# Recommender with attention pooling: the item's share of the first attention layer becomes an addition on VectorE instead of a third accumulating matmul

**Profiler page.** How to read it: one execution, slowest core, us unless ns; L and a number is a source line. 1 busy time by engine, 2 the same in 40 slices (tenths; PEclk the granted TensorE clock), 3 DMA queues, 4 the chain that set the end, 5 groups by cost and what they waited for, 6 DMA issues and landing times.

```text
span 606.5 us, 7699 instructions
## 1 busy us (share of the span) xinstructions
PE 471.1 (78%) x1642; PEld 245.9 (41%) x1643; DVE 372.1 (61%) x1033; ACT 181.9 (30%) x429; POOL 438.6 (72%) x460
## 2 busy tenths in 40 slices
PE   0058979959878689695989689795998779886993
PEld 0024445425444345442545245442554335433552
DVE  7665674555663457756577557755578457846652
ACT  2011522223322134242433134222343234332431
POOL 7777777777777777777777777777777777777700
PEclk9999995666895759997799759966699869995996
DMA  5711112411113111311112111311121111211210
GB/s 79 59 29 24 28 24 28 30 26 26 28 22 28 29 26 27 25 28 28 26 24 27 29 26 27 26 27 26 28 24 27 29 26 25 27 28 24 26 5 1
DMA packets 21062, 16.67 MB, mean 27 GB/s; under 512 B 13245, under 2 KB 13745, under 8 KB 21009
## 3 DMA queue, kind: packets, MB, share of 16 engines
q0 software_dynamic: 14272, 14.64, 18.3%
q1 hardware_dynamic: 6305, 1.56, 1.3%
q10 hardware_dynamic: 432, 0.01, 0.0%
HBM read 16.18 MB, written 0.00 MB: 27 GB/s over the span
## 4 chain that ended last, share of the span: by engine, by line
POOL 27%; PE 24%; issue 23%; DVE 17%; DMA 3%; ACT 3%; DVEq 2%; POOLq 1%; ACTq 0%; SPq 0%
POOL hist L439 24%; PE p_h L667 4%; PE p_h L693 4%; DVE pooled L1067 4%; PE p_h L698 4%; PE p_score L674 3%; PE p_h L700 3%; DMA hist<-in_L_rec_hist_W,index_head 3%; DVE weighted L1063 2%; PE p_T L686 2%; DVE top L933 2%; DVE unsorted L936 2%; POOL x_rows L425 2%; POOL x_slots L432 1%; DVE x_now L918 1%
## 5 line engine op out<-in xcount | busy, mean ns | idle before, releaser
L439 POOL DMA_INDIRECT hist<-in_L_rec_hist_W,index_head x430 | 418.0, 972 | 131.6 <-issue 128.9
L667 PE MATMUL p_h<-h,w 128*64 128x512 f32 x126 | 80.2, 723 | 38.7 <-ACT h L544 38.6
L700 PE MATMUL p_h<-productT,w_product 128*128 128x512 f32 x124 | 81.2, 743 | 21.8 <-DVE productT L1089 21.8
L674 PEld LDWEIGHTS p_score<-w,h 64*128 64x128 f32 x504 | 72.3, 214 | 46.4 <-issue 26.5
L1089 DVE TENSOR_TENSOR productT<-p_T,itemT 128x512 f32<-128x512 f32 x62 | 42.9, 691 | 66.2 <-ACT histT L539 54.7
L693 PE MATMUL p_h<-itemT,w_item 64*128 x124 | 81.3, 740 | 0.0
L1067 DVE TENSOR_REDUCE pooled<-weighted 128x65 f32<-128x585 f32 x63 | 75.6, 1199 | 9.2 <-DVE weighted L1063 0.2
L698 PE MATMUL p_h<-histT,w_hist 128*128 128x512 f32 x124 | 81.2, 741 | 0.0
L674 PE MATMUL p_score<-w,h 64*128 64x2 f32 x504 | 71.6, 261 | 1.0 <-ACT h L523 1.0
L686 PE MATMUL p_T<-identity,hist 128*128 128x128 f32 x248 | 47.6, 325 | 25.4 <-DMA hist<-in_L_rec_hist_W,index_head 16.0
L533 ACT ACTIVATE p_e<-unit_scores,neg_max 128x9 f32<-128x9 f32 x63 | 17.1, 271 | 152.8 <-DVE neg_max L1055 152.8
(11 more groups left out here) (153 smaller groups left out, 420.2 us busy)
## 6 DMA issues: line engine op xcount, KB each, us to landing
hist<-in_L_rec_hist_W,index_head POOLq DMA_INDIRECT x430, 2.5
history<-in_r_history_seq SPq DMA_DIRECT2D x1, 800.0 KB, 5.1
x_rows<-in_L_rec_user_W,ids_clamped POOLq DMA_INDIRECT x8
mw_lo<-in_L_rec_mW SPq DMA_DIRECT2D x1, 128.0 KB
x_slots<-in_L_rec_item_W,ids_clamped POOLq DMA_INDIRECT x8, 5.4
mw<-in_L_rec_mW SPq DMA_DIRECT2D x1, 128.0 KB
x_rows<-in_r_user_dense SPq DMA_DIRECT2D x1, 100.0 KB
mw_pool<-in_L_rec_mW SPq DMA_DIRECT2D x1, 64.0 KB
```

Source lines behind the costliest of these rows:

```text
L439: pool.indirect_dma_start(hist[:, unit, k, :], None, hist_W, bass.IndirectOffsetOnAxis(ap=index[:, k:k + 1], axis=0),).then_inc(semaphore, 16)
L667: nc.tensor.matmul(p_h1[0:2 * A1, :], w1[:, :], h0[:, s, :], start=True, stop=True).then_inc(layer1_done[s], 1)
L674: last = nc.tensor.matmul(p_score[:, s * UNIT + 2 * k:s * UNIT + 2 * k + 2], h1[:, s, k * P:(k + 1) * P], w2[:, :], start=True, stop=True)
L700: nc.tensor.matmul(p_h0[:, :], w_product[:, :], productT[:, s, :], start=False, stop=True).then_inc(layer0_done[s], 1)
```

**Timings so far.**

| | before |
|---|---|
| runs | 603.26, 610.68, 612.34 us, median 610.68 |
| profiled execution | 608.27 us, span 606.5 us |
| TensorE matmul busy | 471.1 us (78%) |
| GpSimd busy | 438.6 us (72%) |
| VectorE busy | 372.1 us (61%) |
| ScalarE busy | 181.9 us (30%) |
| mean granted TensorE clock | 0.841 |
| chain that ended last | POOL 27%, PE 24%, issue 23%, DVE 17%, DMA 3%, ACT 3% |

**Task.**

```python
hist = hist_W[history_seq]                       # [1024, 200, 64], gathered
t = i_emb[:, None, :]                            # the item's own embedding
feat = concatenate([hist, t, hist * t, hist - t], axis=-1)
h = relu(feat @ aW0 + ab0)                       # first layer
h = relu(h @ aW1 + ab1)
scores = (h @ aW2 + ab2)[..., 0]                 # ids that are 0 are masked
w = softmax(scores, axis=-1)
pooled = einsum('bl,bld->bd', w, hist)
x = concatenate([u_emb, i_emb, c_emb, d_emb, user_dense, item_dense, pooled], axis=-1)
return sigmoid(mlp(x))                           # three layers
```

**Patch.** The item's share of the first layer, with its bias, is computed once for all 1024 items ahead of the loop (two matmuls and two activations into item_term). In each unit the matmul with w_item is gone. VectorE adds item_term to p_h0, writing h0 to SBUF, and ScalarE's relu works on h0 in place, ahead of the exponentials instead of behind them. On TensorE the w_hist matmul stands ahead of layer2.

```diff
+            for c in range(2):          # ScalarE, ahead of the loop
+                act.wait_ge(item_term_summed, c + 1)
+                nc.scalar.activation(item_term[:, c * N:(c + 1) * N], p_terms[c][:, :], ACT.Identity,
+                                     bias=b0[:, :]).then_inc(item_term_ready, 1)
...
                 put_scores(1 - s, g)
+                act.wait_ge(item_added[s], g + 1)
+                nc.scalar.activation(h0[:, s, :], h0[:, s, :], ACT.Relu).then_inc(relu0_done[s], 1)
                 exponentials(1 - s, g * 2 + (s - 1))
-                act.wait_ge(layer0_done[s], g + 1)
-                nc.scalar.activation(h0[:, s, :], p_h0[:, :], ACT.Relu, bias=b0[:, :]).then_inc(relu0_done[s], 1)
...
+            for c in range(2):          # TensorE, ahead of the loop
+                nc.tensor.matmul(p_terms[c][:, :], w_item[:, :], itemT[0:D, c * N:(c + 1) * N],
+                                 start=True, stop=True).then_inc(item_term_summed, 1)
...
+            pe.wait_ge(item_term_ready, 2)
             pe.wait_ge(fold_step, 5)
...
                 layer1(1 - s, g)
 
-                pe.wait_ge(relu0_done[1 - s], g + s)
-                pe.sem_inc(pe_passed, 1)
-                nc.tensor.matmul(p_h0[:, :].rearrange("p (k b) -> p k b", k=HALF), w_item[:, :],
-                                 itemT[0:D, bass.ds(t * P, P)].unsqueeze(1).broadcast_to([D, HALF, P]),
-                                 start=True, stop=False)
+                pe.wait_ge(item_added[1 - s], g + s)
+                pe.wait_ge(copied[s], g + 1)
+                nc.tensor.matmul(p_h0[:, :], w_hist[:, :], histT[:, s, :], start=True, stop=False)
                 layer2(1 - s, g)
-                pe.wait_ge(copied[s], g + 1)
-                nc.tensor.matmul(p_h0[:, :], w_hist[:, :], histT[:, s, :], start=False, stop=False)
                 pe.wait_ge(product_ready[s], g + 1)
...
                     itemT[:, bass.ds(t * P, P)].unsqueeze(1).broadcast_to([2 * D, HALF, P]), ALU.mult).then_inc(product_ready[s], 1)
                 between()
 
+                dve.wait_ge(layer0_done[s], g + 1)
+                nc.vector.tensor_tensor(
+                    h0[:, s, :].rearrange("p (k b) -> p k b", k=HALF), p_h0[:, :].rearrange("p (k b) -> p k b", k=HALF),
+                    item_term[:, bass.ds(t * P, P)].unsqueeze(1).broadcast_to([P, HALF, P]),
+                    ALU.add).then_inc(item_added[s], 1)
```

More of the change, by code:

```diff
@@ L158, in build_recommender @@
         itemT = sb("itemT", [2 * D, TILES * P])
+        item_term = sb("item_term", [2 * A0, TILES * P])
         histT = sb("histT", [2 * D, SLOTS, N])
@@ L210, in build_recommender @@
         p_cd, p_z = p_misc2[CD_AT:CD_AT + CD, 2 * P:3 * P], p_misc2[:, 3 * P:3 * P + 1]
-        p_items = [p_T, p_e]
+        p_items, p_terms = [p_T, p_e], [p_h0, p_m0]
         user_ids_loaded = sem("user_ids_loaded")
@@ L238, in build_recommender @@
         itemT_copied = sem("itemT_copied")
+        item_term_summed = sem("item_term_summed")
+        item_term_ready = sem("item_term_ready")
         items_doubled = sem("items_doubled")
@@ L262, in build_recommender @@
         layer0_done = slot_sems("layer0_done")
+        item_added = slot_sems("item_added")
         relu0_done = slot_sems("relu0_done")
@@ L679, in _, with pe_unit @@
             pe.reg_mov(late_blocks, 0)
-            def pe_unit(t, g, s, unit, rows_landed, count):
+            def pe_unit(g, s, unit, rows_landed, count):
                 pe.wait_ge(product_ready[1 - s], g + s)
@@ L775, in _ @@
                     for s in range(SLOTS):
-                        pe_unit(t, before + v, s, v * SLOTS + s, landed[v][s], whole)
+                        pe_unit(before + v, s, v * SLOTS + s, landed[v][s], whole)
                         for step in mlp_steps.get((v, s), []):
@@ L781, in _ @@
                     for s in range(SLOTS):
-                        pe_unit(t, before + (HEAD - 1), s, (HEAD - 1) * SLOTS + s, rows_ready[s], late_blocks)
+                        pe_unit(before + (HEAD - 1), s, (HEAD - 1) * SLOTS + s, rows_ready[s], late_blocks)
                     with pe.If(columns > REST_START):
@@ L788, in _ @@
                                     for s in range(SLOTS):
-                                        pe_unit(t, before + (pair * 2 + (HEAD + b)), s, UNITS + b * SLOTS + s, rows_ready[s],
+                                        pe_unit(before + (pair * 2 + (HEAD + b)), s, UNITS + b * SLOTS + s, rows_ready[s],
                                                 late_blocks)
@@ L801, in _ @@
         def _(dve):
-            for counted in (*product_ready, *block_pooled, block_sorted, history_pooled, one_hot_ready, rest_pooled):
+            for counted in (*product_ready, *item_added, *block_pooled, block_sorted, history_pooled, one_hot_ready, rest_pooled):
                 dve.sem_inc(counted, 1)
```

**Forecast.** GpSimd's gathers (547 us) and the compute engines' chain (some 65 us a tile) were taken as nearly tied bounds. Tile growth, set-up and last unit summed to plus 3 to 6 us: 614 us, 8 times in 10 between 602 and 633.

**After the run.** Run time went up by 4.5%.

| | before | changed |
|---|---|---|
| median | 607.14 us (603.26 to 612.34, 4 runs) | 634.06 us (631.25 to 635.75, 4 runs) |
| ratio, 95% interval | | 1.0452 (1.0394 to 1.0509), slower |
| span of the profiled execution | 606.5 us | 629.3 us |
| mean granted TensorE clock | 0.841 | 0.800 |
| TensorE, VectorE, GpSimd busy | 471.1, 372.1, 438.6 us | 445.9, 408.9, 435.0 us |

TensorE has 25 us less to do, VectorE 37 us more, and the kernel is 4.5% slower. These are the costliest groups of the page after, the ones that answer to the earlier trace rows and those around the new addition (L1103). The columns are as before.

A forecast was written before the change was run, and what follows sets the result against it.

The forecast's parts named there:

- That no gain was to be had: GpSimd's 430 gathers, 972 ns each and 0.30 us between them, take 547 us; this floor forbids a large gain.
- The size of the addition: Between the w_product matmul and the relu: one added VectorE pass over 128 x 512, about 0.69 us.
- the direction on VectorE: In a plain unit VectorE becomes the tighter loop, 5.8 to 6.0 us against 5.8 before.
- the gap that was forecast as 0.9: On TensorE: addition and relu take about 1.5 us, 0.6 us of transposes cover part, some 0.9 us stay open.
- the tile's sum: Per tile: about plus 4 us, less 2 to 3 us won at half clock, giving plus 1 to 2 us.
- the units at half clock: After each tile's start the removed w_item matmul took 2.07 us; its removal wins 2 to 3 us per tile.
- The rival that was named: TensorE's gaps prolong half clock after tile starts; two or three more 9 us units per tile, about 650 us; no separate chance.
- The end of the kernel: In the last unit, the change gives 1 us back.
- The set-up: Ahead of the loop, the set-up grows by about 2 us.
- The slack in the first half: In the first half, some of the per-tile growth of 1 to 2 us falls into waits for gathers.

**Why the prediction was wrong.**

The forecast was 614 us, 602 to 633, no change by 2%; the kernel went from 607.1 to 634.1 us, 4.5% slower.

**The main cause** is that the addition became a link in series between engines that had worked side by side: the w_product matmul, the addition on VectorE, the relu on ScalarE, and behind the relu both layer1 on TensorE and, in ScalarE's own queue, the exponentials that VectorE's running softmax waits for. Taken apart on the chip: with the w_item matmul away and nothing put in its place the kernel took 606.6 us (ratio 0.996); with a VectorE pass of nearly the same size that waits for nothing 612.2 us (1.006); with that pass behind the w_product matmul 618.2 us (1.014); with the relu made to wait for the pass as well 633.5 us (1.042), which is the changed kernel's time (1.045). So of the 4.9 points between the first and the changed kernel about 1.0 is VectorE's time, 0.8 its wait for TensorE, and 2.8 what stands behind the addition: the relu, layer1 and the exponentials.

Of the last two the traces show the exponentials more plainly. When the relu was made to wait, VectorE's work stayed the same (409.2 and 408.5 us), its idle time ahead of the first step that uses the exponentials grew from 9.2 to 20.6 us, and its wait for the w_product matmul did not grow (37.8 and 36.2 us); the two spans differ by 10.6 us. TensorE's wait for the relu grew from 0.9 to 64.0 us, but its wait for the copied transposes fell from 57.5 to 3.9. The exponentials were never put back ahead of the relu, so how the 2.8 points divide stays open.

**That no gain was to be had: right.** GpSimd's 430 gathers at about 1.25 us were named as a floor. With the matmul away alone TensorE had 36.5 us less to do, and the time fell by 0.4%, with an interval that includes none.

**The size of the addition, and the direction on VectorE: right.** The addition took 691 ns, as forecast. For a unit at full clock the forecast was 5.8 to 6.0 us with VectorE as the tighter loop; two additions in such a stretch start 5.95 us apart (332.45 and 338.40 us):

```profile
332.45 0.69 DVE L1103 TENSOR_TENSOR h<-p_h,item_term 128x512 f32<-128x512 f32 x1 [0.30 <-PE p_h L708]
...
333.95 1.04 PE L679 MATMUL p_h<-h,w 128*64 128x512 f32 x2 [1.10 <-ACT h L551]
...
337.24 1.12 PE L708 MATMUL p_h<-productT,w_product 128*128 128x512 f32 x2 [0.21 <-DVE productT L1097]
...
338.40 0.69 DVE L1103 TENSOR_TENSOR h<-p_h,item_term 128x512 f32<-128x512 f32 x1 [0.32 <-PE p_h L708]
```

The wait of 1.10 us ahead of layer1 is the gap that was forecast as 0.9. What the forecast did not name is the exponentials, which the change also put behind the relu: VectorE's idle time ahead of their first use went from 10.8 to 16.9 us in all.

**The step that failed is the tile's sum, "plus about 4 us, less 2 to 3 us won in the units at half clock: plus 1 to 2 us".** Tiles 4 to 7 took 71.7 us each instead of 67.4, plus 4.3, and both terms were mis-sized. In the mean of these tiles six units grew by 5.4 us together, not 4, and the other two, the second above all, shrank by 1.0 us, not 2 to 3.

The gain was small since at half clock the loop of addition, relu, layer1, w_hist, layer2 and w_product is the longer one. The rows of a tile's second unit show the matmuls at twice their length, behind a wait for the relu:

```profile
499.24 1.94 PE L679 MATMUL p_h<-h,w 128*64 128x512 f32 x2 [3.18 <-ACT h L551]
501.11 2.08 PE L705 MATMUL p_h<-histT,w_hist 128*128 128x512 f32 x2
503.12 1.86 PE L686 MATMUL p_score<-w,h 64*128 64x2 f32 x8
504.91 2.08 PE L708 MATMUL p_h<-productT,w_product 128*128 128x512 f32 x2
```

The additions on both sides of these rows start 9.3 us apart (497.74 and 507.02 us). In the mean of tiles 4 to 7 the second unit shrank from 8.8 to 8.0 us; with the matmul away and nothing put in its place it took 7.2 us, so the addition and what hangs on it took back half of the gain.

The cost was large in two places for which the forecast had no term. The last unit, with the turn to the next tile in it, grew from 11.0 to 13.2 us in the mean; 1.4 us of that is idle time of VectorE ahead of the next tile's first product, of which the cause was not tried. And the seventh unit grew from 6.5 to 7.4 us: its w_hist matmul took over 1.5 us in all four of these tiles, before in one. The forecast priced the units at half clock as if there would be as many as before.

**The rival that was named, a clock that stays low because of the gaps, was in part true, and was kept out of the sum.** It was to be two or three more units per tile at 9 us instead of 6, for which 650 us is even too little (16 to 24 units of 3 us are 48 to 72 us). The granted clock fell from 0.841 to 0.800, and 22 instead of 12 of the 62 w_hist matmuls took over 1.5 us, ten more. Besides the stretch at a tile's start there was one behind the sixth unit, where VectorE's 3.03 us reduction holds back the addition. Of tiles 4 to 7 the kernel before had half clock there in the fifth alone, the changed kernel in all four. The changed kernel's fifth tile in windows of 3 us (the window and its length, busy us of TensorE, of its weight loads, of VectorE, ScalarE and GpSimd, then the granted clock, the DMA share and GB/s):

```profile
392.00:395.00 3.00, 3.00 (x16) 1.92 (x15) 3.00 (x2) 0.00 (x0) 2.39 (x3) 1.00 0.18 33
395.00:398.00 3.00, 0.84 (x4) 0.19 (x2) 2.13 (x10) 1.46 (x4) 2.12 (x3) 1.00 0.13 22
398.00:401.00 3.00, 3.00 (x9) 1.40 (x8) 2.48 (x4) 0.68 (x1) 2.36 (x3) 0.61 0.13 25
401.00:404.00 3.00, 3.00 (x9) 1.84 (x10) 1.52 (x8) 0.27 (x1) 2.37 (x3) 0.50 0.15 29
```

TensorE is busy 0.84 of 3 us, and the clock goes from 1.00 (2.4 GHz) to 0.50 (1.2 GHz). In the fifth tile the kernel before was at 0.50 too (396 to 402 us). In the sixth, at the same place, the changed kernel fell to 0.55 (470 to 473 us) behind 1.34 us of work in 3 us, where the kernel before stayed at 1.00 (457 to 472 us). With one more matmul in each unit, put where TensorE waits for the relu, the clock was 0.862 and the time 627.0 us, 7 us less than the changed kernel. The Trainium skill, "TensorE: Matmul & The Clock Gate", section "What's actually happening", says that the throttled state is the default and that activity releases it; the trace agrees, with 0.84 us of work in 3 us ahead of the fall, and the kernel with the filler is in line with it: its tiles 4 to 7 took 68.1 us each instead of 71.7, over half of that in the second unit, which was at half clock before the change too. How much of the relu's part is clock stays open: making the relu wait added 15 us while the mean clock of the profiled executions was the same, 0.820 and 0.822.

**The end of the kernel was forecast 1 us shorter and came 3.8 us longer** (34.6 us behind the last gather's start instead of 30.8). The set-up, forecast 2 us longer, was 0.9 us longer (the first product starts at 52.8 us instead of 51.9). The forecast looked at the last unit alone; the changed kernel is further behind the gathers when they end, and its final tile took 45.7 us from x_pool to x_pool instead of 41.9.

**The slack in the first half took up what it was expected to.** No gather waited for x_pool up to 426 us. What came after was not absorbed: waits of 6.3, 6.4 and 11.2 us.

**What to carry to other kernels.**

Work taken off a busy engine and put on an idler one is priced by the chain it joins, not by its length: 0.69 us of VectorE cost 1.0% when nothing hung on it, 1.8% with its wait for the matmul, and 4.6% with the relu behind it, all against the kernel with neither matmul nor pass. Before a pass is put between two engines, ask what stands behind it in its engine's queue and what stands behind its consumer in that one's. Where the gaps it opens may lower TensorE's clock, put the clock into the sum, with the number of units at half clock as a term.

**What the runs showed of the hardware.**

- More work made a kernel faster: 48 us of matmuls whose result is overwritten, in the gaps of TensorE, went with a granted clock of 0.862 instead of 0.800 and 627.0 us instead of 634.1 (the intervals of the two ratios just touch).
- The place of 0.69 us of work is worth some 17%: ahead of the sorts instead of behind them the same addition gave 747.5 us, at a clock of 0.675.
- The addition did not slow GpSimd's gathers (965 ns in the mean, 972 before), but a pass of VectorE with both inputs in SBUF did. In the changed kernel:

```profile
313.28 0.94 POOL L443 DMA_INDIRECT hist<-in_L_rec_hist_W,index_head  x1 [0.30 <-issue]
314.50 1.82 DVE L905 TENSOR_TENSOR wrapped<-keys,row_of 128x1600 f32<-128x1600 f32 x1
314.52 2.61 POOL L443 DMA_INDIRECT hist<-in_L_rec_hist_W,index_head  x1 [0.30 <-issue]
```

  The gather that starts with the pass over the keys takes 2.61 us instead of 0.94. All eight gathers that start during such a pass end 0.81 to 0.82 us behind the end of the pass, wherever in it they start (1.63 to 2.61 us long); those already under way when it starts keep their 0.94 us. The Trainium skill, "SBUF — State Buffer", section "Terms", names a port pair that VectorE and GpSimd share, held by one of them for a full instruction; the trace agrees, with 0.81 to 0.82 us from the pass's end to the gather's each time.
- At each tile's turn VectorE's first product came 1.7 us in the mean behind the copy ahead of it in the changed kernel (11.8 us in seven waits; 0.33 us each before), with nothing waited for. The same shows where the relu waits for the pass (11.6 us in seven). Where it doesn't, and in the kernel before, a like wait stands one step later, ahead of the sort's first maximum, and is shorter (5.0 to 6.3 us in seven or eight). Its cause was not tried.
